# Layer 0's attention drain: row 3's values and half A's output product, norm, router, choice and placement one step sooner

## What was changed

The step tables become one per layer, and in layer 0 row 3's values, output eviction and output transposition move from steps 13, 13 and 14 to 12, 12 and 13; rows 2 and 3 have their second transposition in steps 13 and 14 in place of 14 and 15. Half A's out_proj and add_and_stats move from step 16 to 15, its ln_normalise, ln_transpose and ln_evac from 17 to 16, router, choose, ranks and place from 18 to 17, place_experts from 20 to 19. Layer 1 keeps its steps.

```diff
--- before.py
+++ after.py
@@ -216,13 +216,15 @@
         SB = lambda l, j: 4 * B * l + j + 1
         BB = lambda l, b: l * B + b + 1
         y_bank = lambda layer, half: (2, 1 if layer == 0 else 7)[half]
-        VALUE_UNITS = {2 * b + 7: (2 * b, 2 * b + 1) for b in range(5)}
-        VALUE_UNITS.update({16: (10, 11), 17: (12,), 18: (13,), 19: (14,), 20: (15,)})
-        O_DONE = {2 * b + 7: b for b in range(5)}
-        O_DONE.update({16: 5, 18: 6, 20: 7})
-        O_T = {2 * b + 8: b for b in range(5)}
-        O_T.update({17: 5, 19: 6, 21: 7})
-        A_T = {10: 0, 12: 1, 14: 2, 15: 3, 17: 4, 18: 5, 20: 6, 22: 7}
+        VALUE_UNITS = [{2 * b + 7 - (layer == 0 and b == 3): (2 * b, 2 * b + 1) for b in range(5)} for layer in range(2)]
+        O_DONE = [{2 * b + 7 - (layer == 0 and b == 3): b for b in range(5)} for layer in range(2)]
+        O_T = [{2 * b + 8 - (layer == 0 and b == 3): b for b in range(5)} for layer in range(2)]
+        A_T = [{10: 0, 12: 1, 13: 2, 14: 3}, {10: 0, 12: 1, 14: 2, 15: 3}]
+        for layer in range(2):
+            VALUE_UNITS[layer].update({16: (10, 11), 17: (12,), 18: (13,), 19: (14,), 20: (15,)})
+            O_DONE[layer].update({16: 5, 18: 6, 20: 7})
+            O_T[layer].update({17: 5, 19: 6, 21: 7})
+            A_T[layer].update({17: 4, 18: 5, 20: 6, 22: 7})
         grouped = lambda n: n % 2 == 0 and n <= 2 * B
         FLIP = 2 * (1 - LAG % 2)
         K_BANK = [[0, 1, 2, 3, 4, 5, 6, 3], [0, 2, 1, 2, 3, 4, 5, 0]]
@@ -545,9 +547,9 @@
                         ln_evac_ring()
                     if layer == 1 and n == 11:
                         guard_evac()
-                    if n in O_DONE:
-                        o_evac(O_DONE[n])
-                    if layer == 0 and n == 17:
+                    if n in O_DONE[layer]:
+                        o_evac(O_DONE[layer][n])
+                    if layer == 0 and n == 16:
                         ln_evac(1, 0)
                     if layer == 0 and n == 16:
                         keys_evac(1, 0)
@@ -728,21 +730,21 @@
                     b, odd = divmod(n, 2)
                     if layer == 1 and odd and b < B:
                         clip_tops(b)
-                    if n == 16:
+                    if n == 15 + layer:
                         add_and_stats(0)
-                    if layer == 0 and n == 18:
+                    if layer == 0 and n == 17:
                         choose(0)
-                    if n in A_T:
-                        ot(n, A_T[n])
-                    if layer == 0 and n == 17:
+                    if n in A_T[layer]:
+                        ot(n, A_T[layer][n])
+                    if layer == 0 and n == 16:
                         ln_normalise(1, 0)
-                    if n in O_T:
-                        norm(n, O_T[n])
+                    if n in O_T[layer]:
+                        norm(n, O_T[layer][n])
                     if layer == 1 and n in (15, 22):
                         guarded(n // 16)
-                    if layer == 0 and n == 18:
+                    if layer == 0 and n == 17:
                         place(0)
-                    if layer == 0 and n == 20:
+                    if layer == 0 and n == 19:
                         place_experts(0)
                     if layer == 1 and n == 17:
                         ln_normalise(3, 0)
@@ -1149,18 +1151,18 @@
                         for i in range(2):
                             if 0 <= m < 2 * B:
                                 score_t(m, i, k)
-                    if n in A_T:
-                        a_transpose(n, A_T[n])
-                    if n in O_T and grouped(n):
-                        o_transpose(n, O_T[n])
+                    if n in A_T[layer]:
+                        a_transpose(n, A_T[layer][n])
+                    if n in O_T[layer] and grouped(n):
+                        o_transpose(n, O_T[layer][n])
                     if n % 2 == 0 and 2 <= n <= 2 * B:
                         top_transpose(n // 2 - 1)
                     second_half(layer, n)
-                    if n == 16:
+                    if n == 15 + layer:
                         out_proj(0)
-                    if layer == 0 and n == 18:
+                    if layer == 0 and n == 17:
                         router(0)
-                    for u in VALUE_UNITS.get(n, ()):
+                    for u in VALUE_UNITS[layer].get(n, ()):
                         values(2 * u)
                         values(2 * u + 1)
                     if layer == 1 and n == 11:
@@ -1168,17 +1170,17 @@
                         pe.wait_ge(guard_cnt, 1)
                         mm(ps[:, 6, 256:256 + B], wcol(1, "wv")[0:DC, :], ctxsum[:], start=True, stop=True)
                         mm(ps[:, 6, 256 + B:256 + B + 1], ones[:], nan_rows[:], start=True, stop=True).then_inc(guard_tot, 1)
-                    if n in O_T and not grouped(n):
-                        o_transpose(n, O_T[n])
+                    if n in O_T[layer] and not grouped(n):
+                        o_transpose(n, O_T[layer][n])
                     if layer == 0 and n == 16:
                         pe.wait_ge(s_top, SB(0, 4 * B - 1))
                         k_proj(1, 0)
+                        ln_transpose(1, 0)
                     if layer == 0 and n == 17:
                         k_proj(1, 1)
-                        ln_transpose(1, 0)
+                        ranks(0)
                     if layer == 0 and n == 18:
                         k_proj(1, 2)
-                        ranks(0)
                     if layer == 0 and n == 19:
                         pe.wait_ge(k_sb, 10)
                         k_proj(1, 3)
```

## The program it belongs to

```python
def _L0_xattn_ref(x, y, Wq, bq, Wkv, bkv, Wo, bo):          # 16 heads of 8
    q = (jnp.einsum('bld,ed->ble', x, Wq) + bq).reshape(b, l, h, dh)
    ...
    att = jax.nn.softmax(jnp.einsum('blhd,bmhd->blmh', q, k) * scale, axis=2)
    out = jnp.einsum('blmh,bmhd->blhd', att, v).reshape(b, l, d)
    return jnp.einsum('bld,ed->ble', out, Wo) + bo

def _L0_ffn_ref(x, router_w, expert_fc, expert_proj):       # 8 experts, one per token
    probs = jax.nn.softmax(jnp.einsum('btd,ed->bte', x, router_w), axis=-1)
    mask = jax.nn.one_hot(jnp.argmax(probs, axis=-1), E, dtype=x.dtype)
    ...
    return jnp.einsum('ebtd,bte->btd', out_e, mask)

x = x + _L0_xattn_ref(_layernorm(x, axis=-1), ctx_768, ...)
x = x + _L0_ffn_ref(_layernorm(x, axis=-1), ...)
x = x + _L1_xattn_ref(_layernorm(x, axis=-1), ctx_768, ...)
x = x + _L1_ffn_ref(_layernorm(x, axis=-1), ...)
```

## Baseline

| what | value |
|---|---|
| median of 3 runs | 253.29 us (251.26 to 254.78) |
| profiled execution, own time | 251.55 us |
| its span | 249.8 us |
| TensorE (PE) busy | 227.5 us, 91% |
| VectorE (DVE) busy | 163.6 us, 65% |
| ScalarE (ACT) busy | 121.5 us, 49% |
| GpSimd (POOL) busy | 70.3 us, 28% |
| chain that ended last | PE 74%, DVE 13%, DMA 5% |

### Its profile

The page is one execution under the profiler, slowest core; times in us unless marked ns, Lnnn a source line. Parts: engine busy times, 40 slices in busy tenths (PEclk is TensorE's granted clock), DMA queues, the critical chain, the costliest instruction groups (busy, mean ns, idle before and its releaser), DMA issues.

```text
span 249.8 us, 6706 instructions
## 1 busy us (share of the span) xinstructions
PE 227.5 (91%) x2522; PEld 176.5 (71%) x2522; DVE 163.6 (65%) x521; ACT 121.5 (49%) x231; POOL 70.3 (28%) x93
## 2 busy tenths in 40 slices
PE   8889888999998999999985489999889999999993
PEld 8447566776755999998974355787766668667773
DVE  2695645866445775559436742879637993879994
ACT  2554444665575555665600336655356437433440
POOL 8560000001061077745440440755530100000000
PEclk9999979999999999999998557999999999999998
DMA  6980161124004012421121110112200000000101
GB/s 225 401 346 4 54 119 47 49 91 133 3 32 127 3 43 80 146 77 34 50 59 44 43 44 3 47 49 89 86 3 1 0 3 0 3 0 14 31 3 42
DMA packets 12420, 16.39 MB, mean 66 GB/s; under 512 B 1332, under 2 KB 9524, under 8 KB 12260
## 3 DMA queue, kind: packets, MB, share of 16 engines
q1 hardware_dynamic: 10756, 13.39, 17.3%
q0 software_dynamic: 960, 1.97, 2.5%
q10 hardware_dynamic: 672, 0.59, 0.7%
HBM read 11.31 MB, written 3.95 MB: 61 GB/s over the span
## 4 chain that ended last, share of the span: by engine, by line
PE 74%; DVE 13%; DMA 5%; issue 3%; ACT 3%; POOL 1%; SPq 0%; DVEq 0%; ACTq 0%; POOLq 0%
PE ps L1056 12%; PE ps L1231 11%; PE ps L1219 11%; PE ps L964 6%; PE ps L1098 5%; PE ps L1298 5%; PE ps L1308 5%; DVE mx L670 5%; PE ps L1064 4%; PE ps L1020 3%; DMA work<-moe_y 2%; PE ps L1259 2%; PE ps L983 2%; DMA q<-mT 2%; PE ps L977 1%
## 5 line engine op out<-in xcount | busy, mean ns | idle before, releaser
L670 DVE TENSOR_REDUCE mx<-ps 128x4 f32<-128x512 f32 x64 | 41.1, 685 | 26.4 <-PE ps L1056 26.4
L511 ACT ACTIVATE PT<-ps 128x512 f32<-128x512 f32 x64 | 35.9, 590 | 35.2 <-PE ps L1064 35.2
L1056 PE MATMUL ps<-k,q 32*128 32x128 f32 x512 | 39.5, 300 | 8.7 <-DVE mx L670 6.5
L1056 PEld LDWEIGHTS ps<-k,q 32*128 32x128 f32 x512 | 33.9, 201 | 18.0 <-DVE mx L670 13.3
L1064 PE MATMUL ps<-q,k 32*128 32x128 f32 x512 | 40.6, 301 | 0.0
L1064 PEld LDWEIGHTS ps<-q,k 32*128 32x128 f32 x512 | 34.1, 202 | 1.9 <-issue 1.9
L1231 PEld LDWEIGHTS ps<-proj,work 128*128 128x128 f32 x256 | 30.7, 192 | 5.7 <-issue 5.7
L617 ACT ACTIVATE work<-ps,fc 128x512 f32<-128x512 f32 x32 | 21.4, 687 | 24.0 <-PE ps L1219 22.5
L1231 PE MATMUL ps<-proj,work 128*128 128x128 f32 x256 | 31.1, 275 | 0.0
L1219 PE MATMUL ps<-xT,fc 128*128 128x512 f32 x64 | 30.1, 593 | 0.0
L404 POOL DMA_INDIRECT moe_y<-ys,tok_i x22 | 21.8, 990 | 24.1 <-DVE ys L890 12.1
(11 more groups left out here) (151 smaller groups left out, 303.6 us busy)
## 6 DMA issues: line engine op xcount, KB each, us to landing
proj<-in_proj SPq DMA_DIRECT2D x1, 2048.0 KB, 12.0
fc<-in_fc SPq DMA_DIRECT2D x8, 256.0 KB, 3.1
slots_x<-xs SPq DMA_DIRECT2D x2, 709.5 KB, 12.2
fc<-in_w SPq DMA_DIRECT2D x8, 129.0 KB, 2.3
proj<-in_w SPq DMA_DIRECT2D x8, 128.0 KB, 2.5
wr<-in_wr SPq DMA_DIRECT2D x1, 913.0 KB, 7.6
xs<-slots_x SPq DMA_DIRECT2D x2, 322.5 KB, 4.1
xs<-slots_x SPq DMA_DIRECT2D x2, 258.0 KB, 3.1
```

The lines of the kernel that those rows point to most:

```text
L511: nc.scalar.activation(PT[:, j % PTR, :], ps[:, ring_at(layer, ("st", j)), :], ACT.Exp, scale=SCALE).then_inc(b_done, 1)
L670: nc.vector.tensor_reduce(mx[:, b, 4 * g:4 * g + 4], ps[:, S_BANK(layer, j), :].rearrange("p (k m) -> p k m", m=M), axis=AX, op=ALU.max).t ...
L1056: ins = mm(ps[:, S_BANK(layer, 2 * n + i), P * k:P * k + P], q4[r:r + 32, k, L * b:L * b + L], k4[r:r + 32, k, M * b:M * b + M], start=Tru ...
```

## On the chip

Run time went up by 4.2%.

The changed kernel takes 261.44 us (median of 10 runs, 260.23 to 263.56) against 252.23 us for the kernel before (10 runs, 248.95 to 254.78). The ratio is 1.0415, 95% interval 1.0362 to 1.0469: slower by 4%, some 9 us, where the forecast had added 2.95 us to its base of 253.29 us and had 258.2 us as the upper end of the range. The profiled execution took 262.95 us with a span of 261.2 us; its mean granted TensorE clock is 0.928, that of the kernel before 0.956.

A forecast was written before the change was run, and what follows sets the result against it. The prediction took TensorE's instruction order to bound the kernel where the change acts. Waits of 1.3 + 1.15 + 0.5 = 2.95 us on 253.29 us gave about 256.2 us; it predicted 256.0 us, range 252.8 to 258.2 us.

The forecast's parts named there:

- the two main waits: TensorE waiting for VectorE's OT copies in step 13 (net 1.3 us) and step 17 (1.15 us).
- Nothing to gain but TensorE's idle time: From 45 to 63 us, TensorE's order binds; running half A sooner removes no work and gains at most 0.58 us.
- The wait in step 13, net 1.3 us: Row 3's output transposition waits some 1.7 us for row 2's OT behind two maxima; net 1.3 us lost.
- The wait in step 17, 1.15 us: Row 5's output transposition waits for ot(4) behind choose(0); 16 value matmuls cover 0.54 us, leaving 1.15 us of stall.
- Two small waits, 0.5 us, a guess: Waits for normalised rows ahead of ln_transpose in step 16 and key eviction ahead of the router, 0.5 us between them.
- The sum of the waits, 2.95 us: Whole kernel: 1.3 us in step 13, 1.15 in step 17 and 0.5 of small waits add 2.95 us.
- The base, 253.29 us: Time of the kernel before, to which the forecast added 2.95 us.
- Nothing behind it gives that back, since half B's chain is only shifted: Behind the waits, half B's chain merely starts later, so the full 2.95 us stays in the kernel's time.
- Half A's slots hardly sooner: The ranks come behind step 17's stall, so half A's slots are ready hardly sooner; no size given.

## Review

### Why the prediction was wrong

The direction and the two main waits were right, the size was not: 256.0 us had been predicted with 258.2 us as the upper end, and 261.44 us was measured, a ratio of 1.0415 to the kernel before. The waits account for some 3 of the 9 us; the larger part is a mechanism that the prediction did not have.

The main cause of the measured outcome is the clock that TensorE is granted in the drain. The change leaves TensorE idle for 1.45 us in step 13 and for up to 1.19 us in step 17. In 18 of 20 executions of the changed kernel the mean clock over the span then was 0.921 to 0.937, against 0.946 to 0.969 in 31 executions of the kernel before. In the first profile of the changed kernel the clock was 0.5 from about 64.4 to 84.9 us, a stretch in which TensorE sets the end, and from 66.2 us on has work without a break. All three profiles of the changed kernel show such a fall between 44 and 95 us; the profile of the kernel before, and six profiles of variants with a wait filled, a wait removed or the change made in part, show a full clock there (all six are of executions whose mean clock was high). The instructions from row 5's output transposition to half B's output product took 20.7 us there and 11.9 us, 8.8 us less, with the wait of step 17 filled by seven unused matmuls. With that filling the kernel took 254.98 us against 261.14 us unfilled on the same chip, and in 16 executions of it the mean clock was 0.950 to 0.970. The changed kernel itself, in the one execution on that chip that kept the clock (0.963), took 254.31 us, so the low clock costs 6.8 us of its median. Moving one VectorE instruction group (OT of row 4 ahead of the expert choice) in place of filling gave 252.20 us against 251.03, ratio 1.0069, again with the clock at its usual level. Whether the same unused matmuls placed outside the wait would keep the clock as well was not tested.

Step by step:

- **Nothing to gain but TensorE's idle time.** Right. In the kernel before TensorE was busy without a gap in the drain, and half B's chain opens the expert stage. The 0.26 us of idle time from 45 to 50 us did go, and nothing else came of it.
- **The wait in step 13, net 1.3 us.** Right. TensorE waited 1.45 us, where 1.7 us had been forecast, for VectorE's copy of row 2 into OT, which stands behind two maxima. The net loss comes out as forecast. The transposed scores of step 16 begin at 57.69 us in place of 55.00; less the 1.09 us of the output product that now runs ahead of them and 0.26 us by which this execution was late at 44 us already, that is 1.34 us. (In the chains of the kernel before and of the changed one, start us, us, what:)

```profile
55.00 1.09 PE ps L1064 x16
57.69 1.09 PE ps L1066 x16
```

- **The wait in step 17, 1.15 us.** Right: TensorE waited 1.19 us for row 4's copy into OT, behind the expert choice, where the clock was full. In the first profile of the changed kernel it reads 0.76 us, as the values ahead of it ran at half clock and covered more of it.
- **Two small waits, 0.5 us, a guess.** Too much: TensorE waited 0.10 us ahead of the router, and ahead of the transposition of half A's rows the chain shows no wait.
- **The sum of the waits, 2.95 us.** Right in size: the three waits measured add up to 2.6 us (1.34, 1.19 and 0.10), and the two executions of the changed kernel that kept the clock took 2.0 and 2.9 us more than the kernel before (254.31 against 252.36, 254.33 against 251.41). The filled kernels, in which the filling outlasts a wait by some tenths, do not fix it more closely: with step 17's wait filled it was 2.6 us in one measurement (254.98 against 252.36) and 5.3 us in another (256.35 against 251.03), with both filled 4.1 us (255.53 against 251.41). Why 5.3 us in the one is open.
- **The base, 253.29 us.** The median of three executions; over ten it is 252.23, so the forecast stood 1.1 us too high for this alone. That brought it nearer to the measured time by luck.
- **"Nothing behind it gives that back, since half B's chain is only shifted".** This step failed. It took the drain's work for a constant that is merely shifted, and so put the change of its duration at nothing. The same work took 8.8 us longer in the first profile of the changed kernel, since the clock at which it ran fell with the waits. The profile of the kernel before had shown such dips: its PEclk digits have a 7 in the sixth slice and a 5, 5, 7 behind the expert stage. In the sixth slice the clock was at 0.5 from about 33.2 to 36.6 us, behind three gaps of TensorE of 0.4 to 0.8 us between 28 and 33 us (the longest in the timeline, and the first and last stretch of the dip):

```profile
30.92 0.38 PE L1056 MATMUL ps<-k,q 32*128 32x128 f32 x2 [0.81 <-DVE mx L670]
33.00:34.00 1.00, 1.00 (x24) 1.00 (x28) 0.38 (x1) 0.39 (x1) 0.00 (x0) 0.60 0.81 82
36.00:37.00 1.00, 0.66 (x15) 0.20 (x4) 0.02 (x1) 0.28 (x1) 0.00 (x0) 0.70 0.59 208
```

The prediction had PEclk 1.00 in the rows of the drain's start and gave the clock no term.
- **Half A's slots hardly sooner.** They came later: the cast that completes them starts at 70.59 us in place of 68.92. Even with the clock kept by filling step 17's wait it is 69.88 us. The expert choice did start sooner (64.46 us against 65.30), but the ranks that follow it stand behind the wait of step 17 in TensorE's order: their last matmuls end at 68.75 us in place of 67.08. The prediction had this reason.

Which of the two waits is to blame can be told only in part. With step 17's wait removed or filled, 24 executions had mean clocks of 0.950 to 0.970, 20 of them with step 13's wait still there. With only step 13's wait filled two of four still had the low clock. With row 3's values, output and transpositions moved and half A's work left in its old steps (step 13's wait without that of step 17) one of four had a clock of 0.940 and took 257.44 us. So the wait of step 17 matters most; that the one of step 13 adds to it is likely, but rests on two of four executions. That a fall was seen at 53.3 us, and another at 64.4 us, both ahead of the wait of step 17, shows that this wait is not the trigger of each single fall; what exactly was then enough is left open.

The Trainium skill, page "TensorE: Matmul & The Clock Gate", section "A second HAM failure mode: psum-queue depth-cycling", tells of another kernel, which cycles through PSUM banks, that TensorE idled briefly between its groups of matmuls so often that the clock swung between its two levels. The traces agree in that short gaps went with such swings, though here they were few: the longest gap in the steps in question was 1.45 us and the clock went to 0.5 within the next steps. The same page says in Part 1, section "What's actually happening", that the number of matmuls that run slow at the start of one kernel differs from run to run. In the middle of this kernel the place of the falls differed as well: 64.4 us, 53.3 and 70.4 us, and 66.1 us in three profiles.

### What to carry to other kernels

When a TensorE-bound stretch is reordered, do not price the new idle gaps of TensorE by their length alone: here 2.6 us of waits brought a further 6 to 9 us, because the work behind them ran at half clock. Before an instruction of TensorE that waits for VectorE is moved ahead, look at what VectorE does between the signal and the wait; here an expert choice of 1.3 us stood ahead of a 0.34 us copy that TensorE needed, and swapping the two took away nearly all of the loss. Read the PEclk column of each stretch and the mean clock of every run beside its time, and where a gap cannot be avoided, try filling it with unused matmuls.

### What the runs showed of the hardware that was not expected

The clock, once at 0.5, stayed there for 20.5 us in the first profile of the changed kernel (64.4 to 84.9 us), although TensorE had work without a gap longer than 0.1 us from 66.2 us on; in its other two profiles it came back after 6.8, 10.2 and 13.7 us. Matmuls whose result nobody uses can pay: seven of them in a wait, 1.76 us of TensorE time, made the kernel 6 us faster (254.98 against 261.14 us). And one kernel can have two times, 254.3 us and about 261 us, on one chip within one series of executions, with the mean clock (0.963 and 0.93) telling which one was had.
